# Layer-norm rows multiplied out on VectorE in two halves instead of on GpSimd, and the side steps of windowed attention placed at other units

## The chip, the core and the metric

The kernel runs on one core of one Trainium2 chip. A core has TensorE (PE: matrix products and transposes into PSUM; its weight loads are shown apart as PEld), VectorE (DVE), ScalarE (ACT), GpSimd (POOL) and SyncE (SP, which here only issues DMAs), each with its own instruction stream, executed in order. They meet through semaphores. The metric is the device time of one execution, in microseconds (us). The profile is one execution of the program, recorded by the hardware profiler.

## The reference, cut to what matters

Eight sequences of 512 tokens with 256 features (`x` is 8 x 512 x 256, all in float32) go through a mixture-of-experts layer, a windowed attention layer and the same experts again, each behind a layer norm without weights:

```python
x = x + 0.5 * ffn(layernorm(x))      # 4 groups of 2 experts; a token goes to one group
x = x + attn(layernorm(x))           # 16 heads of 16; windows of 128 rows, stride 64
x = x + 0.5 * ffn(layernorm(x))

def layernorm(x):                    # over the 256 features
    return (x - mean(x)) / sqrt(var(x) + 1e-5)

# attention, for each of the 7 windows of a sequence
scores = q_w @ k_w.T * scale + pos_bias
merged[window] += softmax(scores) @ v_w      # overlapping windows, then divided by counts
attn = merged @ Wo + bo
# routing of the ffn: the group with the largest sigmoid(x @ macro_w) is taken
```

So each sequence needs two normalised copies during the attention stage: one of the attention's input (for q, k and v), and one of the attention's result (for the router of the second expert layer).

## The kernel before

The program has three stages after each other. Stage one routes all tokens of the first expert layer and runs it over 35 tiles of 128 sorted rows (to about 510 us of the span). Stage two is the attention, from about 544 to 1143 us. Stage three is the second expert layer, with 35 tiles again.

**Stage two** is what the change touches. Its loop is written out by hand as `batch(b, par, first_, last)`, once on each engine. A batch is one sequence and has 28 units (`UNITS`): 7 windows (n) times 4 groups of 4 heads (q), unit u = 4n + q. In unit u each engine does:

- TensorE: `scores` of unit u + 2 (L1110), then `turn` of unit u (four transposes of the probabilities, L937), then `values` of unit u - 1 (L1137), and in every fourth unit (u % 4 == 2) `factors` (L1148, which needs GpSimd's `rexp`).
- VectorE: `biased` of unit u + 2 (four instructions L1583, each with the row minimum), `copy_pt` of unit u (L1602), and once per window the reciprocal `inverse` (L1609) and the product `weigh` (L1616).
- ScalarE: the four exponentials of unit u (L892) and once per window `copy_values` (L883).
- GpSimd: once per window, at q == 0, `expand` (L655) and `accumulate` (L641).

The waits that couple them: the exponentials of a unit need its `biased`; `turn` needs the exponentials; `values` needs `copy_pt`; and `scores` of u + 2 need `biased` of u + 1, so that VectorE, when it stops, stops TensorE about two units later.

**Side steps.** Beside the units, and inside the same in-order streams, run the small pieces of two pipelines, placed by the tables `SIDE` (batches 0 to 6) and `SIDE_LAST` (batch 7): a step named at unit u is executed by its engine at the end of unit u, by ScalarE at the end of unit u + 2.

- The *prep* pipeline makes q, k and v of batch b + 1: `stats0`, `stats1` (VectorE, L1297, two tiles each), `norm` (GpSimd: eight small operations ending in the power -0.5, L671), `normal` (GpSimd: four instructions L679 that write the tile `xa`), `turn_prep` (TensorE, eight transposes of `xa`, L937), `copy_prep` (ScalarE, L788), then `k0`, `k1`, `q0`, `q1` (TensorE L1076; ScalarE takes the high half, VectorE the low half) and `v0` to `v3` (L1084, L876).
- The *route* pipeline takes the attention result of batch b - 1: `o0` to `o3` (TensorE L1097), `add0` to `add3` (VectorE L1622), `r_stats0` to `r_stats3`, `r_norm`, `r_normal` (GpSimd again, same functions as above), `turn_route` (TensorE), `copy_route` (ScalarE), `logits0`, `logits1` (TensorE L951), `exp_logits`, `pick0`, `pick1` (VectorE), `choose0`, `choose1` (GpSimd), `rank` (TensorE), `rank_base` (VectorE), `place` and `scatter` (GpSimd; four indirect DMAs, L580, about one us each on that engine).

Each GpSimd step stands in GpSimd's stream in the order of the units, so `expand` of a unit that is a multiple of four stands ahead of the side steps of that unit and behind those of the units ahead of it. TensorE's `turn_prep` and `turn_route` wait for the semaphore `xa_ready`, four counts each, and everything behind them on TensorE waits with them. Batches 1 to 6 are two batches per pass of a hardware loop, so there is a loop edge in front of batches 1, 3, 5 and 7.

`normalise` (L1276) is VectorE's own version of `normal`. It already exists in the program before: stage one and the start and end of stage two use it on all four tiles.

## Time and profile before

| | |
|---|---|
| time, median of 3 runs (lowest, highest) | 1531.36 us (1530.24, 1532.25) |
| the profiled execution's own time | 1527.01 us |
| its span | 1525.0 us |
| busy in the span: TensorE, VectorE, ScalarE, GpSimd | 79%, 57%, 43%, 27% |
| attention stage, 544 to 1143 us | 599 us |
| the same, per batch, middle of the stage | 75 to 81 us |

The profiled execution took 2.0 us more than its span, and 4.3 us less than the median. Busy shares are averages over three stages that have different limits, so the numbers that matter come from views of the attention stage alone.

### The profile page before, as it was taken

What the parts mean: (1) busy time and instruction counts of PE and PEld (TensorE: products, weight loads), DVE (VectorE), ACT (ScalarE), POOL (GpSimd) and SP (SyncE); (2) the same over time, 40 slices, a digit from 0 to 9 for tenths busy, and PEclk for the clock granted to TensorE, in tenths of its full rate; (3) what the DMA queues carried; (4) which work ended last, traced back from release to release, by engine and by line L of the source; (5) the groups of instructions that cost most, each with busy time, mean ns of one, the idle gap of its engine ahead of it and who ended that gap; (6) DMA issues with size and microseconds to landing.
All of it is one profiled execution on the core that took longest, in us unless ns stands there. A gap on an engine that the chain in (4) does not pass through costs nothing.

```text
span 1525.0 us, 32769 instructions
## 1 busy us (share of the span) xinstructions
PE 1211.7 (79%) x8327; PEld 805.1 (53%) x8328; DVE 861.8 (57%) x3459; ACT 653.2 (43%) x2354; POOL 412.3 (27%) x632
## 2 busy tenths in 40 slices
PE   4422599999999369887787878787773899999996
PEld 4422366666666235555555555555452466666664
DVE  5689544444444448766666766777753344444442
ACT  1105322232232159766667766677750222222221
POOL 3322211111111222445444545454542011111111
PEclk9999999999999669978888988898975899999998
DMA  9600452000000334222313131313006121000000
GB/s 299 232 27 23 151 180 59 20 14 14 14 17 21 106 67 105 58 48 65 70 61 74 61 74 59 76 59 75 29 29 248 49 59 49 14 14 14 17 14 14
DMA packets 64028, 102.18 MB, mean 67 GB/s; under 512 B 8816, under 2 KB 42736, under 8 KB 63152
## 3 DMA queue, kind: packets, MB, share of 16 engines
q1 hardware_dynamic: 57104, 82.14, 18.6%
q0 software_dynamic: 6816, 18.81, 3.5%
q8 instruction: 43, 0.70, 0.2%
q14 instruction: 65, 0.53, 0.1%
HBM read 58.26 MB, written 36.36 MB: 62 GB/s over the span
## 4 chain that ended last, share of the span: by engine, by line
PE 52%; DVE 11%; POOL 11%; issue 10%; ACT 4%; DMA 2%; POOLq 1%; DVEq 0%; SPq 0%; ACTq 0%
PE bank L986 25%; PE bank L937 8%; PE bank L1004 8%; PE bank L1076 4%; POOL xa L679 3%; DVE w_all L1583 3%; DVE hb L1412 2%; ACT sl L803 2%; POOL sorted_rows L580 2%; PE bank L1137 2%; ACT w_all L892 2%; PE bank L1110 2%; DVE w_all L1602 1%; PE bank L951 1%; PE bank L1148 1%
## 5 line engine op out<-in xcount | busy, mean ns | idle before, releaser
L892 ACT ACTIVATE w_all<-w_all 128x128 f32<-128x128 f32 x896 | 348.2, 390 | 133.7 <-DVE w_all L1583 132.9
L986 PE MATMUL bank<-w_all,xt 128*128 x1680 | 390.3, 383 | 11.9 <-DVE xt L1424 3.5
L1583 DVE CUSTOM_DVE_ANT_0 w_all<-bank,w_all 128x128 f32<-128x128 f32 x896 | 205.3, 285 | 191.4 <-PE bank L1110 176.9
L986 PEld LDWEIGHTS bank<-w_all,xt 128*128 128x128 f16 x1680 | 165.0, 98 | 196.4 <-issue 36.6
L1412 DVE SCALAR_TENSOR_TENSOR hb<-bank,ew,sl 128x512 f32<-128x512 f32 x140 | 105.0, 750 | 207.2 <-ACT sl L803 207.2
L1004 PE MATMUL bank<-w_all,ht 128*128 x1680 | 206.2, 273 | 1.2 <-DVE yt L1437 1.2
L803 ACT ACTIVATE sl<-bank,back 128x512 f32<-128x512 f32 x140 | 95.9, 685 | 238.6 <-PE bank L986 238.6
L1004 PEld LDWEIGHTS bank<-w_all,ht 128*128 128x128 f16 x1680 | 164.2, 98 | 19.4 <-issue 1.7
L937 PE MATMUL bank<-ident,w_all 128*128 128x128 f32 x896 | 157.7, 304 | 16.6 <-ACT w_all L892 10.8
L892 ACT ACTIVATION_READ_ACCUMULATOR w_all<-w_all 128x1 f32 x896 | 167.6, 187 | 0.0
L937 PE MATMUL bank<-ident,xa 128*128 128x128 f32 x192 | 44.8, 410 | 144.7 <-DVE xa L1276 85.5
L1602 DVE COPY w_all<-bank 128x512 f32<-128x512 f32 x224 | 153.7, 686 | 6.9 <-PE bank L937 6.9
L937 PEld LDWEIGHTS bank<-ident,w_all 128*128 128x128 f32 x896 | 119.7, 158 | 36.2 <-ACT w_all L892 25.7
L807 ACT ACTIVATE xt<-bank 128x256 f16<-128x256 f32 x70 | 26.9, 384 | 245.9 <-PE bank L937 245.9
L1424 DVE SCALAR_TENSOR_TENSOR xt<-bank,xt 128x256 f16<-128x256 f32 x70 | 29.8, 425 | 159.6 <-ACT xt L807 159.6
L655 POOL TENSOR_SCALAR w_all<-w_all 128x256 f32<-128x256 f32 x56 | 52.0, 928 | 234.9 <-DVE w_all L1609 234.4
L594 POOL DMA_INDIRECT mid<-yt,yidx x35 | 33.7, 962 | 301.3 <-DVE yt L1437 301.3
L594 POOL DMA_INDIRECT out<-yt,yidx x35 | 33.6, 960 | 300.2 <-DVE yt L1437 291.2
L937 PEld LDWEIGHTS bank<-ident,xa 128*128 128x128 f32 x192 | 35.9, 214 | 149.2 <-POOL xa L679 55.2
L1430 DVE TENSOR_TENSOR ht<-bank,ht 128x512 f16<-128x512 f32 x140 | 95.3, 680 | 0.6 <-ACT ht L812 0.6
L937 PE MATMUL bank<-ident,hb 128*128 128x128 f32 x560 | 84.1, 273 | 0.0
L812 ACT CAST ht<-bank 128x512 f16<-128x512 f32 x140 | 81.5, 582 | 2.1 <-PE bank L937 2.1
(221 smaller groups left out, 1682.7 us busy)
## 6 DMA issues: line engine op xcount, KB each, us to landing
big<-sorted_rows SPq DMA_DIRECT2D x70, 130.5 KB, 2.1
saved<-w_all SPq DMA_DIRECT2D x16, 512.0 KB, 2.8
w_all<-saved SPq DMA_DIRECT2D x4, 2048.0 KB, 14.7
big<-spread SPq DMA_DIRECT2D x48, 128.0 KB, 5.0
w_all<-mid SPq DMA_DIRECT2D x9, 512.0 KB, 3.6
big<-in_L_attn_hidden_states SPq DMA_DIRECT2D x8, 512.0 KB, 4.3
w_all<-in_L_ffn_gate_w SPq DMA_DIRECT2D x8, 512.0 KB, 11.0
w_all<-in_L_ffn_up_w SPq DMA_DIRECT2D x8, 512.0 KB, 10.4
```

What stands on the lines that cost most here:

```text
L594: pool.indirect_dma_start(dst, bass.IndirectOffsetOnAxis(ap=yidx[:, 0:1], axis=0), yt[:], None).then_inc(y_scattered, 16)
L803: nc.scalar.activation(sl[:, e], bank[2 * e][:], ACT.Silu, scale=back[:, 0:1]).then_inc(silu_done, 1)
L812: nc.scalar.copy(ht[:, e, 0], bank[4 + e][:]).then_inc(ht_high, 1)
L892: a = nc.scalar.activation(prob[:, u % NB, h], sbias[:, u % NB, h], ACT.Exp, bias=nmax[:, u % NB, h:h + 1], scale=-1.0, accum_out=rsum[:, ...
L937: return nc.tensor.transpose(dst, src, ident[:])
L986: mm = nc.tensor.matmul(bank[2 * e + w][:], xt[:, hx, c, :], flat(gu16[:, bass.ds(g * E + e, 1), w, hw, c, :]), start=(i == 0), stop=(i == ...
L1004: mm = nc.tensor.matmul(bank[6][:, 0:D], ht[:, e, hh, f * P:(f + 1) * P], flat(d16[:, bass.ds(g * E + e, 1), hw, f, :]), start=(e == 0 and ...
L1076: mm = nc.tensor.matmul(bank[6 + m][:], w[:, c, m * P:(m + 1) * P], xnt[:, c, :], start=(c == 0), stop=(c == DC - 1))
L1412: nc.vector.scalar_tensor_tensor(out=hb[:, e], in0=bank[2 * e + 1][:], scalar=ew[:, e:e + 1], in1=sl[:, e], op0=ALU.mult, op1=ALU.mult).th ...
L1430: nc.vector.tensor_tensor(ht[:, e, 1], bank[4 + e][:], ht[:, e, 0], ALU.subtract).then_inc(ht_ready, 1)
L1583: i = nc.vector.tensor_tensor_reduce(out=sbias[:, u % NB, h], in0=bank[u % 2][:, h * W:(h + 1) * W], in1=nbias[:, head(u, h)], scale=1.0, ...
L1602: nc.vector.tensor_copy(pt_s[:, u % 2], bank[2 + u % 2][:]).then_inc(pt_ready, 1)
```

## The change

`normal` goes away on GpSimd. The small steps of the norm (`norm`) stay there. VectorE gets `norm0`, `norm1` and `r_norm0`, `r_norm1`, each of which calls the existing `normalise` on two of the four tiles. The tables change: `stats0` and `stats1` share unit 0 with `norm`; `turn_prep` and all steps behind it stand one unit earlier; `r_norm` stands two units earlier than it did, at unit 14; `turn_route` stands one unit earlier, and so do the steps behind it; `scatter` goes from unit 27 to unit 25, with `place`. In the last batch (`SIDE_LAST`) `r_norm` is one unit earlier, at 11; `turn_route` to `place` are one unit later (`turn_route` at 15), and `scatter` stays at 22.

```diff
-        SIDE = {0: ("stats0",),
-                1: ("stats1", "norm"),
-                2: ("normal",),
-                5: ("turn_prep", "copy_prep", "residual"),
-                6: ("k0", "high_k0"),
...
-                17: ("v3", "copy_v3", "r_normal"),
-                19: ("turn_route", "copy_route"),
...
-                27: ("scatter",)}
+        SIDE = {0: ("stats0", "stats1", "norm"),
+                2: ("norm0",),
+                3: ("norm1",),
+                4: ("turn_prep", "copy_prep"),
+                5: ("k0", "high_k0", "residual"),
...
+                16: ("v3", "copy_v3", "r_norm0"),
+                17: ("r_norm1",),
+                18: ("turn_route", "copy_route"),
...
+                25: ("rank_base", "place", "scatter")}
@@
-            def normal(k, src, mean, rstd):
-                pool.wait_ge(xnt_psum, k * DC + OPEN)
-                pool.sem_inc(piece_open, 1)
-                for t in range(TB):
-                    pool.tensor_scalar(xa[:, t, :], src[:, t, 0:D], mean[:, t:t + 1], rstd[:, t:t + 1],
-                                       ALU.subtract, ALU.mult).then_inc(xa_ready, 1)
@@
+                        if s in ("norm0", "norm1"):
+                            normalise(prep_use(b + 1), xb, mean_b[:], ln_t[:, 4, :], int(s[-1]))
+                        if s in ("r_norm0", "r_norm1"):
+                            norm_route(route_use(b - 1), stage, int(s[-1]))
```

**VectorE, units 2 and 3 of a middle batch.** Before, between the copies of units 2 and 3 there are only the four score instructions (shown here from the copy of unit 2 on):

```order
L1602 COPY w_all<-bank2 128x512 [waits pv_done,pt_psum]
L1576 REGISTER_ALU
L1583 ISA w_all<-bank1,w_all 128x128 [waits s_done,p_ready]
L1583 ISA w_all 128x1
L1583 ISA w_all<-bank1,w_all 128x128
L1583 ISA w_all 128x1
L1583 ISA w_all<-bank1,w_all 128x128
```

After, in the same place, the first two tiles stand behind a wait for `rstd_ready`, and `biased` of unit 5 behind them:

```order
L1590 COPY w_all<-bank2 128x512 [waits pv_done,pt_psum]
L1260 REGISTER_ALU
L1262 ISA [waits rstd_ready]
L1264 TENSOR_SCALAR xa<-w_all,mean_b,ln_t 128x256 [waits xnt_psum]
L1264 TENSOR_SCALAR xa<-w_all,mean_b,ln_t 128x256
L1564 REGISTER_ALU
L1571 ISA w_all<-bank1,w_all 128x128 [waits s_done,p_ready]
```

What moved: two normalising instructions and their wait are now between the copy of unit 2 and the scores of unit 5 (the other two stand likewise at the end of unit 3).

**GpSimd, from the route norm to the next `expand`.** Before, in batch 1, the norm follows `expand` of unit 16, and the four tiles follow the norm:

```order
L671 TENSOR_TENSOR stage<-ln_t,mhalf 128x4 [waits p_norm_step]
L306 REGISTER_ALU
L749 ISA [waits p_norm_step]
L749 COPY stage<-token_no 128x4
L676 ISA
L679 TENSOR_SCALAR xa<-stage 128x256 [waits xnt_psum]
L679 TENSOR_SCALAR xa<-stage 128x256 x3
L651 REGISTER_ALU
L655 TENSOR_SCALAR w_all<-w_all 128x256 [waits rinv_ready,rb_done]
```

After, the norm is followed by the `expand` instructions of units 16 and 20:

```order
L670 TENSOR_TENSOR stage<-ln_t,mhalf 128x4 [waits p_norm_step]
L306 REGISTER_ALU
L739 ISA [waits p_norm_step]
L739 COPY stage<-token_no 128x4
L650 REGISTER_ALU
L654 TENSOR_SCALAR w_all<-w_all 128x256 [waits rinv_ready,rb_done]
L640 TENSOR_TENSOR ctxt1<-ctxt1,w_all 128x2x128 [waits acc_done,ct_ready]
L650 REGISTER_ALU
L654 TENSOR_SCALAR w_all<-w_all 128x256 [waits rinv_ready,rb_done]
L640 TENSOR_TENSOR ctxt1<-ctxt1,w_all 128x2x128 [waits acc_done,ct_ready]
```

What moved: the norm is ahead of both `expand` instructions, not between them, and the four `xa` rows are gone.

**TensorE, at `turn_route`.** Before, the transposes of `xa` follow the values of unit 18, in unit 19:

```order
L1137 MATMUL bank5<-w_all,va1 32x128 [waits pt_ready]
L1137 MATMUL bank5<-w_all,va1 32x128 x3
L1202 REGISTER_ALU [waits res_ready]
L941 ISA [waits v_ready]
L937 MATMUL bank6<-ident,xa 128x128 [waits xa_ready]
L937 MATMUL bank6<-ident,xa 128x128 x3
L937 MATMUL bank7<-ident,xa 128x128 x4
```

After, they stand one unit earlier, behind the `factors` of unit 18:

```order
L1132 REGISTER_ALU
L1136 MATMUL bank4<-ident,w_all 128x128 [waits vsum_ready,rexp_ready]
L1136 MATMUL bank4<-ident,w_all 128x128
L1190 REGISTER_ALU [waits res_ready]
L929 ISA [waits v_ready]
L925 MATMUL bank6<-ident,xa 128x128 [waits xa_ready]
L925 MATMUL bank6<-ident,xa 128x128 x3
L925 MATMUL bank7<-ident,xa 128x128 x4
```

What moved: one unit of scores, turns and values is now behind `turn_route` that was ahead of it; the waits are the same ones.

## Rows read from the trace of the kernel before

**Rows 1.** The page: busy time by engine; shares of the chain that ended last.

```profile
PE 1211.7 (79%) x8327; PEld 805.1 (53%) x8328; DVE 861.8 (57%) x3459; ACT 653.2 (43%) x2354; POOL 412.3 (27%) x632
...
PE 52%; DVE 11%; POOL 11%; issue 10%; ACT 4%; DMA 2%; POOLq 1%; DVEq 0%; SPq 0%; ACTq 0%
```

**Rows 2.** Windows: stretch, length, busy us of PE, PEld, DVE, ACT, POOL, granted clock, DMA.

```profile
774.00:851.00 77.00, 63.48 (x506) 42.66 (x505) 54.23 (x296) 54.19 (x247) 36.86 (x64) 0.87 0.25 65
...
784.00:800.00 16.00, 16.00 (x113) 9.34 (x113) 12.10 (x60) 11.29 (x47) 1.53 (x2) 1.00 0.12 38
...
820.00:829.00 9.00, 9.00 (x79) 7.21 (x77) 5.02 (x30) 5.67 (x25) 1.54 (x2) 0.79 0.01 3
```

**Rows 3.** Waits of TensorE in the attention stage: total us, times, longest.

```profile
PE bank L937 <- POOL xa L679: 59.2, 14, 7.5
...
PE bank L1148 <- POOL w_all L655: 14.8, 7, 4.4
```

**Rows 4.** Timeline (start, us, engine, line, operation), GpSimd, route norm in batch 3.

```profile
811.28 0.21 POOL L663 TENSOR_TENSOR ln_t<-stats 128x4 f32<-128x4 f32 x1
...
813.27 1.04 POOL L671 TENSOR_TENSOR stage<-ln_t,mhalf 128x4 f32<-128x4 f32 x1
...
814.81 4.85 POOL L679 TENSOR_SCALAR xa<-stage 128x256 f32<-128x256 f32 x4
```

**Rows 5.** Timeline, TensorE, batch 4 from `turn_prep` to the end of `turn_route`.

```profile
856.47 1.10 PE L937 MATMUL bank<-ident,xa 128*128 128x128 f32 x8 [2.90 <-POOL xa L679]
...
860.78 0.38 PE L1110 MATMUL bank<-big,w_all 96*128 96x256 f16 x2
...
887.08 0.38 PE L1110 MATMUL bank<-big,w_all 96*128 96x256 f16 x2
888.73 0.38 PE L1110 MATMUL bank<-big,w_all 96*128 96x256 f16 x2
...
895.40 1.97 PE L937 MATMUL bank<-ident,xa 128*128 128x128 f32 x8 [5.49 <-POOL xa L679]
897.16 0.63 PE L1110 MATMUL bank<-big,w_all 96*128 96x256 f16 x2
```

**Rows 6.** Timeline, TensorE, end of `turn_route` in batch 3.

```profile
821.47 0.63 PE L1110 MATMUL bank<-big,qs 96*128 96x256 f16 x2
```

**Rows 7.** Timeline, GpSimd, from the choice of batch 3 to `normal` in batch 4.

```profile
832.54 0.19 POOL L687 COPY seen<-seen 128x4 f32<-128x4 f32 x1 [6.75 <-DVE oh L1291]
...
841.70 1.12 POOL L580 DMA_INDIRECT sorted_rows<-stage,pos  x1 [1.10 <-issue]
...
846.67 0.94 POOL L655 TENSOR_SCALAR w_all<-w_all 128x256 f32<-128x256 f32 x1
...
850.13 1.04 POOL L671 TENSOR_TENSOR ln_t<-ln_t,mhalf 128x4 f32<-128x4 f32 x1
851.57 4.85 POOL L679 TENSOR_SCALAR xa<-w_all,mean_b,ln_t 128x256 f32<-128x256 f32 x4 [0.40 <-POOL ln_t L671]
```

**Rows 8.** Timeline, TensorE, `factors` in unit 2 of batch 4.

```profile
847.66 1.17 PE L1148 MATMUL bank<-ident,w_all 128*128 128x128 f32 x4 [2.03 <-POOL w_all L655]
```

**Rows 9.** Groups in the attention stage: busy us, mean ns, idle before; VectorE, then ScalarE.

```profile
L1583 DVE CUSTOM_DVE_ANT_0 w_all<-bank,w_all 128x128 f32<-128x128 f32 x894 | 204.8, 285 | 172.3 <-PE bank L1110 157.8 <-ACT w_all L892 7.5 <-issue 4.5
L1602 DVE COPY w_all<-bank 128x512 f32<-128x512 f32 x224 | 153.7, 686 | 6.9 <-PE bank L937 6.9
...
L892 ACT ACTIVATE w_all<-w_all 128x128 f32<-128x128 f32 x896 | 348.2, 390 | 133.7 <-DVE w_all L1583 132.9
```

**Rows 10.** Timeline, VectorE, at the start of stage two.

```profile
509.58 1.38 DVE L1276 TENSOR_SCALAR xa<-w_all,mean_b,ln_t 128x256 f32<-128x256 f32 x4 [1.16 <-POOL ln_t L571]
...
511.27 1.22 DVE L1571 TENSOR_SCALAR w_all<-w_all 128x2048 f32<-128x2048 f32 x1
```

**Rows 11.** Timeline, GpSimd: the power of the prep norm in batches 1 and 6.

```profile
613.91 1.04 POOL L671 TENSOR_TENSOR ln_t<-ln_t,mhalf 128x4 f32<-128x4 f32 x1
...
1003.64 1.04 POOL L671 TENSOR_TENSOR ln_t<-ln_t,mhalf 128x4 f32<-128x4 f32 x1
```

**Rows 12.** Timeline, TensorE, batch 7: `turn_route`, and the first logits behind it.

```profile
1108.39 1.94 PE L937 MATMUL bank<-ident,xa 128*128 128x128 f32 x8 [7.49 <-POOL xa L679]
...
1112.13 1.88 PE L951 MATMUL bank<-wr,sl 128*128 128x12 f32 x8
```

More of the change, by code:

```diff
@@ L346, in macaron_kernel @@
                      10: ("add3", "r_stats2"),
-                     11: ("r_stats3",),
-                     12: ("r_norm",),
-                     13: ("r_normal",),
-                     14: ("turn_route", "copy_route"),
-                     15: ("logits0",),
-                     16: ("logits1", "exp_logits"),
-                     17: ("pick0",),
-                     18: ("pick1", "choose0"),
-                     19: ("choose1",),
-                     20: ("rank",),
-                     21: ("rank_base", "place"),
-                     22: ("scatter",)}
-        PREP = ("stats0", "stats1", "norm", "normal", "turn_prep", "copy_prep", "k0", "k1", "high_k0",
+                     11: ("r_stats3", "r_norm"),
+                     13: ("r_norm0",),
+                     14: ("r_norm1",),
+                     15: ("turn_route", "copy_route"),
+                     16: ("logits0",),
+                     17: ("logits1", "exp_logits"),
+                     18: ("pick0",),
+                     19: ("pick1", "choose0"),
+                     20: ("choose1",),
+                     21: ("rank",),
+                     22: ("rank_base", "place", "scatter")}
+        PREP = ("stats0", "stats1", "norm", "norm0", "norm1", "turn_prep", "copy_prep", "k0", "k1", "high_k0",
                 "high_k1", "low_k0", "low_k1", "q0", "q1", "high_q0", "high_q1", "low_q0", "low_q1", "v0", "v1", "v2", "v3",
@@ L741, in batch @@
                             norm(prep_use(b + 1), mean_b[:], ln_t[:, 4, :])
-                        if s == "normal":
-                            normal(prep_use(b + 1), xb, mean_b[:], ln_t[:, 4, :])
                         if s == "residual":
@@ L749, in batch @@
                             pool.tensor_copy(stage_i[:, :, C_TOK], tok).then_inc(tok_put, 1)
-                        if s == "r_normal":
-                            normal(route_use(b - 1), stage, stage[:, :, C_MEAN], stage[:, :, C_RSTD])
                         if s == "choose0":
```

35 lines of the change are left out of this document (17 added, 18 removed).

## The prediction

> **What bounds the kernel now.** I read the page's shares first [rows 1]: no engine is over 79% busy, and GpSimd, at 27%, holds as much of the last-ended chain (11%) as VectorE at 57%. That points to waits behind few GpSimd instructions. The windows of the attention stage say the same [rows 2]: in a round of 77 us VectorE and ScalarE are busy 54 us each and TensorE 63, so none of them is full. The granted clock is 0.87 there: 1.00 from 784 to 800, where TensorE has no gap, and 0.79 from 820 to 829, behind a long wait (the two levels are 1.2 and 2.4 GHz, so the mean is a mixture).
>
> The waits of TensorE then name the place [rows 3]. It stood 59.2 us, 14 times, before transposing `xa`, for the four GpSimd instructions L679. The second is 14.8 us before `factors`, for `expand` (L655).
>
> I describe a middle round by three marks: **R**, the end of the prep norm's power; **T**, the end of `turn_route`; **X**, the start of `choose0`, when the chosen group comes from VectorE. From batch 3 to batch 4 they are T = 821.47 [rows 6], X = 832.54, R = 850.13 + 1.04 = 851.17 [rows 7], and the next T = 897.16 [rows 5]. So T to X is 11.1 us, X to R 18.6, R to T 46.0; together 75.7. The mean of the five rounds from batch 1 to batch 6 is (1003.64 - 613.91) / 5 = 77.95 [rows 11]; the others are longer by loop edges and stretches at the lower clock.
>
> X to R is GpSimd alone, nearly without a gap [rows 7]: choice and place to 841.7, four scatters to 846.7, `expand`, `accumulate` and norm to 851.2. `normal` then runs from 851.57 to 856.42, and TensorE, which had waited 2.90 us, transposes from 856.47 [rows 5]. The same in the route half: the norm could start only behind `expand` of unit 16, at 811.28, and `normal` ran from 814.81 to 819.66 [rows 4]; TensorE waited about 5.5 us in front of it (5.49 in batch 4 [rows 5]).
>
> **Part 1: the tiles on VectorE.** Four tiles cost GpSimd 4.85 us [rows 4, 7]. VectorE's four take 1.38 us [rows 10], about 0.41 for one and 0.325 for each further start, so a half is 0.73 us. Removed from GpSimd are 2 x 4.85 = 9.7 us per batch; VectorE gets 4 x 0.73 = 2.9 us. At 54 of 77 us busy [rows 2] it has room in the mean, but not everywhere. A unit costs it four score instructions at 0.285 us whose starts lie 0.21 apart (0.92 us) and a copy of 0.69 [rows 9], near 1.55; ScalarE's four exponentials take 4 x 0.39 = 1.56 [rows 9]. So `norm0` or `r_norm0` makes a unit of some 2.3 us out of one of 1.55. I take 0.5 us per batch as visible, between 0 (TensorE is the later one in those units) and 2.9 (all on the path).
>
> A rule of the Trainium skill could speak against this part. First the rows: the instruction L1571 goes over 2048 elements in 1.22 us, about 1.7 elements per ns, while L1276 starts a tile of 256 elements every 0.325 us, some 0.8 per ns [rows 10], too slow to tell a fast mode from fixed cost. The Trainium skill (SBUF — State Buffer, Who interferes with whom) says that `tensor_scalar` from SBUF to SBUF can use both ports of VectorE and then shuts GpSimd out for the whole instruction. By that rule each half could hold up GpSimd by at most its own 0.73 us, 2.9 us per batch at worst; in units 2 and 3, GpSimd has nothing queued, so it would leave my sum as it is. No run here shows it yet.
>
> **Part 2: the route half, R to T.** `r_stats3` is now in unit 14 and `r_norm` there too, ahead of `expand` of unit 16. The norm lasts 813.27 + 1.04 - 811.28 = 3.0 us [rows 4]; `r_norm0` comes two units (over 4 us) later, so it should find `rstd` ready. `r_norm1` in unit 17 ends about when TensorE is through `factors` of unit 18. The 5.5 us go, and the transposes run at the higher clock (1.10 us as in the first line of rows 5, not 1.97; 0.9 less). What is late next is VectorE's 0.5 us.
>
> **Part 3: the prep half.** Here the new wait matters. `norm0` waits for R in VectorE's stream, with `biased` of unit 5 queued behind it, so ScalarE's exponentials of unit 5 and TensorE's `scores` of unit 6 are held too. VectorE will be there some 4 us ahead of R, since GpSimd's chain X to R is still 18.6 us, and the units have become faster. From R I add: `norm0` 0.8, `biased` 0.92, copy 0.6, `weigh` 0.33, `norm1` 0.73, so `xa` is whole at R + 3.4 (before: 856.42, R + 5.25). Then `biased` of unit 6 0.92, its exponentials 1.56, `copy_prep` 1.1 on ScalarE: `k0` starts at R + 7.0 and ends at R + 8.9. Before, `k0` ended with its unit at 860.78 [rows 5], R + 9.6, with one unit more done.
>
> From there to the last step `v3` the work is as before: 860.78 to 887.08 is 26.3 us [rows 5]; with one `factors` more inside (0.44) it is 26.7, to R + 35.6. Before, 10.1 us followed, 887.08 to 897.16. After, there is a unit without a step (1.65, as from 887.08 to 888.73 [rows 5]), then scores, turn, values and `factors` of unit 18 (1.65 again), `turn_route` at 0.95, and no wait: T = R + 35.6 + 4.25 = R + 39.9, with some slack 40.1. So **R to T shrinks from 46.0 to about 40.1**.
>
> **Part 4: T to X to R.** The same steps stand at the same distances, T to X 11.1. ScalarE must do the exponentials of unit 20 before `copy_route`, about 1 us later than now; TensorE's logits run at the higher clock, about 1 us less. X to R is one queue of GpSimd work: `choose1` goes ahead of `expand` of unit 24, the scatter directly behind `place`, but the instructions are the same 18.6 us. Moving the scatter costs GpSimd nothing and opens no gap. `expand` of the next batch still waits for the four scatters, and TensorE's `factors` of unit 2 (waited 2.03 us [rows 8]) for it; being one unit later in the count it will wait 1 us or less, inside the time that the chain takes anyway.
>
> So that round goes from 75.7 to about 69.8. The mean round was 2.2 us longer, from loop edges and the lower clock; VectorE's wait leaves TensorE without work for 3 us or so before `k0`, so part of this stays. I take 71.0, **7.0 us less per round, 35 us over five rounds**.
>
> **Part 5: the ends.** Batch 0 has a prep half at the lower clock: 2 us. Batch 6 has its own R to T: 6 us. In batch 7 TensorE waited 7.49 us before `turn_route`, and the logits behind it ran at half clock, 1.88 us a piece [rows 12] against about 1.0; with the norm at unit 11 both go, and the step stands one unit later: 9 us in all, between 6 and 11. The last normalisation, stage one and stage three are as they were.
>
> The sum is 35 + 2 + 6 + 9 = 52 us of 1527.0. The median of the runs is 4.3 us above the profiled execution, in no stage that I can name, so I take it off the median: 1531.4 - 52 = **1479.4 us**. For SyncE nothing is added; `xa_ready`, which lets it load the next batch, comes about 1.8 us sooner.
>
> **The rivals.**
> *The prep half gives its gain back.* `norm0`'s wait stops three engines where `turn_prep` stopped one. If the whole of `turn_prep`, `k0` and `k1` then runs at the lower clock (1.9 us more for each k product, since a product lasts 1.9 us at full clock) and a copy is late by 1 us, a round loses 3 of its 7: 5 x 4 + 2 + 5 + 7 = 34, so 1498 us. For it speaks the clock of 0.79 in [rows 2]; against it, that batch 4 waited 2.03 and then 2.90 us [rows 5, 8] and its `k0` still ended 3.4 us after the transposes.
> *The clock comes back altogether.* If the other rounds lose their extra 2.2 us too and VectorE's 2.9 us hide fully, a round is 68: 5 x 10 + 2 + 7 + 10 = 69, so 1462 us. For: the 5.5 us waits are the long ones. Against: the loop edges stay.
> *Slower.* VectorE's in-order waits become the bound on both sides: `r_norm0` also comes ahead of its `rstd`, because `r_stats3` is late, and each wait costs its length and a refill of the pipeline. It decides from 11 us of new waiting per batch on (6 of the route half, 5 of the prep half); at 13, six batches lose 12 us: 1543. Against it: 4 us between `r_stats3` and `r_norm0` for a norm of 3.0.
> *Nothing of it takes effect.* The order of the instructions shows that it does; a wait for `xa` elsewhere that takes its place is in the first rival.
>
> **How the numbers follow.** Forecast 0.58, first rival 0.22, second 0.13, slower 0.05, no difference 0.02. A measurement of this kernel tells about 0.2%, 3 us, from no change. So faster is 0.93, same 0.02, slower 0.05. The range reaches over the first rival and to the second: 1462 to 1504, wider above than the rival since 2.9 us of VectorE on the path for seven batches (17 us beyond my 0.5) would give 1496.
>
> **What the profile would show.** TensorE's wait for `xa` before `turn_route` gone (from 5.5 to under 0.5 us) in every batch: if not, part 2 is wrong. VectorE waiting for GpSimd's power at `norm0`, 3 to 4 us in batches 2 to 6; `xa` whole 3.4 us after R and `k0` starting at R + 7. Rounds from R to R near 71, with X to R still 18 to 19 us. If rounds are under 69 the chain through GpSimd has become shorter than I think; if over 74, another wait has taken the place, and I would look at ScalarE's `copy_prep` and `copy_route`, and at VectorE in units 14 to 18.

## The result, and the profile after

| | before | after |
|---|---|---|
| median of 4 runs each (lowest, highest) | 1530.8 us (1528.13, 1532.25) | 1479.69 us (1477.36, 1480.61) |
| ratio, 95% interval | | 0.9666 [0.9648, 0.9684] |
| the profiled execution's own time, its span | 1527.01, 1525.0 | 1479.03, 1477.3 |
| mean granted clock | 0.916 | 0.931 |

The changed kernel is 3.3% faster, 51.1 us by the medians and 47.7 us by the spans. Medians here are of fast executions; one of the four of a kernel further down (the new places with GpSimd writing all tiles) was slow, 1603.07 us at a granted clock of 0.818, and is left out. The page's busy times and the shares of its last-ended chain answer to [rows 1]:

```profile
PE 1196.8 (81%) x8327; PEld 790.6 (54%) x8328; DVE 878.3 (59%) x3515; ACT 650.7 (44%) x2354; POOL 344.9 (23%) x576
...
PE 54%; DVE 13%; issue 8%; ACT 7%; POOL 6%; DMA 2%; DVEq 0%; POOLq 0%; SPq 0%; ACTq 0%
```

GpSimd lost 67.4 us of work and VectorE gained 16.5. GpSimd's share of the chain fell from 11% to 6%, ScalarE's rose from 4% to 7%; that last number is the first trace of what the prediction missed.

TensorE's waits in the attention stage (total us, times, longest) answer to [rows 3]. The 59.2 us for `xa` from GpSimd are gone:

```profile
PE bank L1125 <- DVE w_all L1590: 22.0, 34, 2.1
...
PE bank L1136 <- POOL w_all L654: 12.9, 13, 2.8
...
PE bank L939 <- ACT sl L776: 8.9, 8, 1.3
PE bank L925 <- DVE xa L1264: 8.9, 8, 5.6
PE bank L1064 <- ACT xnt L776: 6.8, 7, 1.6
```

Of the 8.9 us for `xa` from VectorE, 5.6 are the last normalisation, which the change leaves as it was. New are the waits for ScalarE's two kinds of copy: `sl` (`copy_route`) before the logits, `xnt` (`copy_prep`) before `k0`; the same view of the kernel before has neither. The wait for VectorE's `copy_pt`, now the longest in total, stood between the two lines of [rows 3], so the wait at `factors` was the third there, and not the second, as the prediction has it:

```profile
PE bank L1137 <- DVE w_all L1602: 16.8, 33, 1.1
```

The marks R, T and X of the prediction, read from the timelines of GpSimd and TensorE, as means over the five rounds from the T of batch 1 to the T of batch 6 (us):

| kernel | T to X | X to R | R to T | round |
|---|---|---|---|---|
| before | 11.54 | 18.98 | 46.90 | 77.42 |
| after | 12.54 | 18.78 | 40.76 | 72.08 |

From the R of batch 1 to the R of batch 6 it was 77.95 before [rows 11] and is (973.22 - 613.04) / 5 = 72.04 now, from these two powers on GpSimd (start and duration):

```profile
612.00 1.04 POOL L670 TENSOR_TENSOR ln_t<-ln_t,mhalf 128x4 f32<-128x4 f32 x1
...
972.18 1.04 POOL L670 TENSOR_TENSOR ln_t<-ln_t,mhalf 128x4 f32<-128x4 f32 x1
```

**The route half.** GpSimd in batch 3, which answers to [rows 4]: the norm no longer stands behind `expand` of unit 16, and no tile follows it.

```profile
788.12 0.21 POOL L662 TENSOR_TENSOR ln_t<-stats 128x4 f32<-128x4 f32 x1 [2.80 <-DVE stats L1285]
...
790.08 1.04 POOL L670 TENSOR_TENSOR stage<-ln_t,mhalf 128x4 f32<-128x4 f32 x1
...
792.12 1.12 POOL L654 TENSOR_SCALAR w_all<-w_all 128x256 f32<-128x256 f32 x1 [0.56 <-DVE w_all L1597]
```

`r_norm0` starts 0.67 us after that power, without a wait, and TensorE transposes the route tiles without a wait, at the higher clock (before: [rows 5, 6]). The first row is VectorE's, the others TensorE's:

```profile
791.79 0.64 DVE L1264 TENSOR_SCALAR xa<-stage 128x256 f32<-128x256 f32 x2
```

```profile
794.84 1.04 PE L925 MATMUL bank<-ident,xa 128*128 128x128 f32 x8
795.71 0.39 PE L1098 MATMUL bank<-big,qs 96*128 96x256 f16 x2
...
798.05 1.06 PE L939 MATMUL bank<-wr,sl 128*128 128x12 f32 x8 [1.16 <-ACT sl L776]
...
800.42 1.88 PE L939 MATMUL bank<-wr,sl 128*128 128x12 f32 x8
```

The last two of these rows are the logits. The first waits 1.16 us for ScalarE, and the second runs at half clock. Before, in batch 3, they had no wait and took 1.23 and 1.06 us:

```profile
823.48 1.23 PE L951 MATMUL bank<-wr,sl 128*128 128x12 f32 x8
...
825.66 1.06 PE L951 MATMUL bank<-wr,sl 128*128 128x12 f32 x8
```

**The prep half.** VectorE in batch 4, at `norm0` and `norm1`: the new wait of 3.54 us, to be seen against [rows 7], where GpSimd did this work.

```profile
826.41 0.73 DVE L1264 TENSOR_SCALAR xa<-w_all,mean_b,ln_t 128x256 f32<-128x256 f32 x2 [3.54 <-POOLq L672]
...
828.84 0.73 DVE L1264 TENSOR_SCALAR xa<-w_all,mean_b,ln_t 128x256 f32<-128x256 f32 x2
```

TensorE there, from the values of unit 3 to the end of `k0` (before: the first rows of [rows 5]):

```profile
828.65 0.43 PE L1125 MATMUL bank<-w_all 128*32 128x128 f32 x8 [2.05 <-DVE w_all L1590]
829.62 1.43 PE L925 MATMUL bank<-ident,xa 128*128 128x128 f32 x8 [0.55 <-DVE xa L1264]
...
833.36 3.78 PE L1064 MATMUL bank<-xnt,w_all 128*128 128x512 f32 x4 [0.45 <-ACT xnt L776]
836.93 0.45 PE L1098 MATMUL bank<-big,w_all 96*128 96x256 f16 x2
```

The windows (columns as in [rows 2]) of the round, of the stretch with the late logits, and of `k0`:

```profile
755.90:826.20 70.30, 61.03 (x522) 40.68 (x519) 55.63 (x298) 53.60 (x247) 27.44 (x56) 0.93 0.28 72
```

```profile
800.40:806.00 5.60, 5.60 (x40) 4.11 (x36) 3.48 (x18) 3.67 (x18) 1.53 (x2) 0.50 0.00 0
...
833.40:837.00 3.60, 3.60 (x5) 1.35 (x6) 0.00 (x0) 1.46 (x8) 2.57 (x2) 0.50 0.00 0
```

TensorE is now busy 61.0 of 70.3 us. In both short stretches it has no gap at all and a granted clock of 0.50, the level of 1.2 GHz, and both follow stretches in which it had stood: 2.35 us busy of 3.4 ahead of the first, 1.40 of 4.0 from 826 to 830 ahead of the second.

### The profile page after: what moved, and what is told of

It reads as the page before. It is cut to its first block, busy times and chain, and to the rows that moved or that the text cites. A ratio compares the mean times of both kernels' runs of the same rounds, so it can differ in the third digit from the quotient of the medians.

```text
span 1477.3 us, 32777 instructions
## 1 busy us (share of the span) xinstructions
PE 1196.8 (81%) x8327; PEld 790.6 (54%) x8328; DVE 878.3 (59%) x3515; ACT 650.7 (44%) x2354; POOL 344.9 (23%) x576
## 3 DMA queue, kind: packets, MB, share of 16 engines
q0 software_dynamic: 6816, 18.81, 3.6%
## 4 chain that ended last, share of the span: by engine, by line
PE 54%; DVE 13%; issue 8%; ACT 7%; POOL 6%; DMA 2%; DVEq 0%; POOLq 0%; SPq 0%; ACTq 0%
PE bank L974 26%; PE bank L992 9%; PE bank L925 7%; PE bank L1064 4%; DVE w_all L1571 4%; ACT w_all L880 4%; PE bank L1085 2%; PE bank L1125 2%; POOL sorted_rows L579 2%; DVE hb L1400 2%; ACT sl L791 2%; DVE w_all L1590 2%; PE bank L1098 1%; PE bank L939 1%; DVE xa L1264 1%
## 5 line engine op out<-in xcount | busy, mean ns | idle before, releaser
L974 PE MATMUL bank<-w_all,xt 128*128 x1680 | 389.3, 382 | 12.1 <-DVE xt L1412 3.6
L925 PE MATMUL bank<-ident,xa 128*128 128x128 f32 x192 | 36.3, 351 | 88.9 <-DVE xa L1264 88.7
L925 PEld LDWEIGHTS bank<-ident,xa 128*128 128x128 f32 x192 | 29.5, 183 | 92.1 <-DVE xa L1264 57.5
## 6 DMA issues: line engine op xcount, KB each, us to landing
w_all<-saved SPq DMA_DIRECT2D x4, 2048.0 KB, 14.8
w_all<-in_L_ffn_gate_w SPq DMA_DIRECT2D x8, 512.0 KB, 10.9
```

The costliest lines, as they stand in the source:

```text
L925: return nc.tensor.transpose(dst, src, ident[:])
L974: mm = nc.tensor.matmul(bank[2 * e + w][:], xt[:, hx, c, :], flat(gu16[:, bass.ds(g * E + e, 1), w, hw, c, :]), start=(i == 0), stop=(i == ...
```

## The experiments

Twelve kernels, each timed beside the kernel before on the same chip (its medians were 1530.8, 1533.5, 1532.2 and 1532.2 us in the four sets of runs), so kernels of different sets are compared by their ratio to it as well. The marks of all are in one table further down.

### Which part of the change does it?

**VectorE's halves at the old places.** The changed kernel, with the tables of before:

```diff
-                2: ("normal",),
+                2: ("norm0",),
+                3: ("norm1",),
...
-                17: ("v3", "copy_v3", "r_normal"),
+                17: ("v3", "copy_v3", "r_norm0"),
+                18: ("r_norm1",),
```

> VectorE normalises in halves as in the change, but every side step stands where it stood before (norm0 at 2, norm1 at 3, r_norm at 16, r_norm0 at 17, r_norm1 at 18, turn_prep at 5, turn_route at 19, scatter at 27). Theory: a round is set by the chain through GpSimd's norms, and the route norm stays behind expand of unit 16. So the prep half gains nothing (0 to 1 us worse), the route half gains 2 to 2.5 us of its 5.5: rounds of 75 to 77 us, 1515 us in all (1508 to 1525). Rival, the 9.7 us per batch taken off GpSimd are the gain wherever the steps stand: within 10 us of the changed kernel, 1480 to 1490.

Measured: 1513.82 us, 0.9892 [0.9857, 0.9927]. A third of the gain. The reason stands on GpSimd (`expand`, then the norm's power) and on VectorE behind it:

```profile
802.21 0.92 POOL L657 TENSOR_SCALAR w_all<-w_all 128x256 f32<-128x256 f32 x1 [7.21 <-DVE w_all L1600]
...
805.66 1.04 POOL L673 TENSOR_TENSOR stage<-ln_t,mhalf 128x4 f32<-128x4 f32 x1
```

```profile
806.89 0.73 DVE L1267 TENSOR_SCALAR xa<-stage 128x256 f32<-128x256 f32 x2 [3.03 <-POOLq L675]
```

With `r_norm` behind `expand` of unit 16, `r_norm0` comes 3.03 us too early and stops VectorE with the copies and scores of the units queued behind it. TensorE's wait for `xa` (59.2 us) is gone, but more than half of it came back under another name: the wait for `copy_pt` grew from 16.8 to 49.7 us.

```profile
PE bank L1128 <- DVE w_all L1593: 49.7, 41, 3.1
```

**The new places, GpSimd still writes all tiles** (`normal` at unit 2; `r_normal` at unit 15, ahead of `expand` of unit 16):

```diff
-                15: ("v2", "copy_v2"),
-                16: ("v3", "copy_v3", "r_norm0"),
-                17: ("r_norm1",),
+                15: ("v2", "copy_v2", "r_normal"),
+                16: ("v3", "copy_v3"),
```

> The tables of the change, but GpSimd normalises all four tiles (normal at 2; r_normal at 15, in batch 7 at 12). Theory: most of the gain is the earlier route norm. xa of the route is then whole about 1.6 us after TensorE comes for it, and expand of unit 16 comes 4.9 us later, which factors of unit 18 waits for: T about 3 us later than in the change, prep half about equal. 1498 us (1490 to 1506). Rival, the engine is what counts: the gain is mostly lost, 1520 us or more.

Measured: 1512.25 us, 0.9884 [0.9841, 0.9927]; my expectation missed by 14 us. GpSimd's four tiles are in time for `turn_route`, but 4.84 us of them now stand ahead of `expand`, and TensorE's `factors` wait for that instead. GpSimd, then TensorE:

```profile
804.66 4.84 POOL L675 TENSOR_SCALAR xa<-stage 128x256 f32<-128x256 f32 x4
809.49 0.92 POOL L651 TENSOR_SCALAR w_all<-w_all 128x256 f32<-128x256 f32 x1
```

```profile
810.47 0.71 PE L1144 MATMUL bank<-ident,w_all 128*128 128x128 f32 x4 [3.08 <-POOL w_all L651]
```

In the stage `factors` wait 31.1 us, against 14.8 before [rows 3], and 28.4 us of waits for `xa` remain. So each part alone gives 17 to 19 us and both together 51. GpSimd has two things to deliver around unit 16, the norm's result and `expand`. The places alone deliver the one late, VectorE alone the other; only together are both in time.

**VectorE writes the route tiles only**, GpSimd the prep tiles, at the new places:

```diff
-                2: ("norm0",),
-                3: ("norm1",),
+                2: ("normal",),
```

> The changed kernel with its new places, except that the prep tiles are written by GpSimd again (four instructions at unit 2, as in the kernel before); VectorE writes the route tiles only. Nothing is left out. Theory (the prediction's part 3: VectorE's halves make the prep tiles whole at R + 3.4, where GpSimd's four make them whole at R + 5.25, but VectorE's wait is gone with them): transposes at R + 5.3, k0 ends at about R + 9.5 against R + 8.9 at the higher clock; the next round's route half is as in the changed kernel; a round of 71.5 to 73.5, in all 1475 to 1486. Rival A (VectorE's wait at norm0 gave the prep half's gain back): the time falls below 1472. Rival B (GpSimd's 4.85 us push expand and TensorE's factors back, as where GpSimd did all tiles at the new places): R to T over 43 us, 1490 to 1505.

Measured: 1483.39 us, 0.9661 [0.9611, 0.9710] (the interval of this set is wide). Its median lies 3.7 us above that of the changed kernel; by ratio the two can't be told apart. R to T is 42.2 us against 40.8. TensorE stands before `turn_prep` as long as VectorE stood at `norm0`:

```profile
834.92 1.97 PE L933 MATMUL bank<-ident,xa 128*128 128x128 f32 x8 [3.72 <-POOL xa L677]
...
838.64 1.98 PE L1072 MATMUL bank<-xnt,w_all 128*128 128x512 f32 x4
```

From R = 829.63 the `k0` starts at R + 9.0 and not at R + 7.1. So, at the new places, the prep half on VectorE is worth at most a few us in all. Going from the second kernel of this series to this one, moving only the route tiles to VectorE, is worth 29 us by the medians and 34 by the ratios.

### What does the wait at `norm0` cost?

**Two more powers on GpSimd, ahead of the scatter, or in its idle time.** The same two instructions (2.02 us), their result unused, first in the chain from X to R, then at unit 5:

```diff
                             pool.wait_ge(tok_put, b)
+                            for i in range(2):
+                                pool.tensor_tensor(junk[:, i], topk_eps[:], mhalf[:], ALU.pow)
                             scatter(b
```

> The changed kernel with two more power operations (about 1.04 us each, into a tile that nobody reads) on GpSimd directly ahead of each scatter in the loop. Theory, the queue X to R sets the round: each round longer by 2.1 us, five rounds and the step from batch 6 to 7, 10 to 13 us: 1491 us, and VectorE's wait at norm0 longer by about 2 us each. Rival, the units set the pace and VectorE's wait of 3.5 us is slack: 1480 us.

> The same two power operations on GpSimd, at unit 5 behind the residual, outside the queue X to R. Theory: GpSimd stands idle there for over 5 us, so nothing changes: 1478 to 1482 us. Rival, any work on GpSimd costs its length: 1491 us.

Measured: 1483.05 us, 0.9678 [0.9644, 0.9712] in the chain, and 1475.13 us, 0.9633 [0.9598, 0.9669] beside it. The place is worth 7.9 us, for equal work. The first expectation missed: in the chain the powers were to cost 10 to 13 us, and they cost 3.4 against the changed kernel. Beside it the time came 3 us under its expected range. A round needs 2.02 us more of GpSimd, and X to R grew by 1.26 us in the rounds into batches 2, 4 and 6 (18.2 to 19.5), as did VectorE's wait (3.5 to 4.8). The rest went into the gap that GpSimd otherwise has before its first indirect DMA, `[1.10 <-issue]` in the changed kernel (as in [rows 7]):

```profile
815.86 2.02 POOL L750 TENSOR_TENSOR junk<-topk_eps,mhalf 128x4 f32<-128x4 f32 x2 [0.18 <-POOL pos L708]
818.06 1.11 POOL L580 DMA_INDIRECT sorted_rows<-stage,pos  x1 [0.18 <-issue]
```

In the rounds across a loop edge `expand` waits for VectorE anyway, and X to R hardly grew. Three rounds of 1.26 us are 3.8, near the 3.4 measured. That the kernel with the powers beside is 4.6 us faster than the changed kernel itself, with work added, is not explained by its queues; the intervals of the two ratios overlap, so it may be no difference. In its trace T to X is shorter (11.69 against 12.54), with the clock at 1.00 all the way from T to X in two of six rounds and in none of the changed kernel's. Why is open, and it is the measure of how far 4 us can be argued here.

**The prep norm one batch ahead.** Statistics and small steps at units 19 and 20 of the batch before, so that only `norm0` and `norm1` remain at units 2 and 3:

```diff
-        SIDE = {0: ("stats0", "stats1", "norm"),
...
-                19: ("logits0",),
-                20: ("logits1", "exp_logits"),
+                19: ("logits0", "e_stats0"),
+                20: ("logits1", "exp_logits", "e_stats1", "e_norm"),
```

> The changed kernel, except that the statistics and the small steps of the prep norm of a batch are done one batch ahead, in units 19 and 20, so that GpSimd's norm (some 4 us with its statistics' wait) no longer stands between the scatters and norm0. Nothing is left out. Theory (GpSimd's queue from the choice to the power, 18.2 to 19.7 us in the changed kernel, is what norm0 waits for, and a round is T to X + X to R + R to T): the queue then ends at expand of unit 0, norm0 finds its rstd ready, the wait of 3.5 us at norm0 in batches 2, 4 and 6 and of 0.8 in 1, 3 and 5 goes, a round loses 2 to 3.5 us, the total 10 to 20: 1460 to 1470. Rival (once the route waits are gone the units themselves, scores to values, pace the round, and the VectorE wait lies beside them): within 3 us of the changed kernel's 1479.7.

Measured: 1464.04 us, 0.9562 [0.9537, 0.9587], 1.0% or 16 us better than the changed kernel. VectorE's waits at `norm0` in the rounds are gone, and a round is 68.97 us, 3.1 less. Of this, 0.8 us lie in T to X and 2.3 between X and the next T. So the wait was on the path: GpSimd's queue set the time of `norm0`. (The edit also takes VectorE's statistics out of unit 0, which no run separates from it.)

**Both prep halves at unit 3**, so that the scores of unit 5 go ahead of the wait:

```diff
-                2: ("norm0",),
-                3: ("norm1",),
+                3: ("norm0", "norm1"),
```

> The changed kernel, with norm0 and norm1 both at the end of unit 3, so that the score instructions of unit 5 go ahead of VectorE's wait and not behind it. Nothing is left out. Theory (the price of the wait is what is queued behind it: scores, exponentials and TensorE's unit 6): one unit of VectorE's work, 1.55 us, goes under the wait; xa is whole at R + 1.5 to 2.3 and not R + 3.35; a round loses 1 to 2 us, the total 6 to 12: 1468 to 1474. Rival (the step k0, not xa, is what comes next, and it stands behind unit 5 anyway): within 3 us of 1479.7.

Measured: 1468.99 us, 0.9581 [0.9560, 0.9601]. The wait in batch 4 is 0.69 us, since VectorE has one unit of its work to do ahead of it:

```profile
823.06 1.38 DVE L1263 TENSOR_SCALAR xa<-w_all,mean_b,ln_t 128x256 f32<-128x256 f32 x4 [0.69 <-POOLq L671]
```

In that batch `xa` is whole 1.6 us after R, where it was 3.35, and R to T fell from 40.76 to 39.06 in the mean; another 0.5 us of the round lie in T to X. This one entry of the table is worth 11 us by the medians, 13 by the ratios: what an in-order wait costs here is set by the work that stands behind it.

### What does the lower clock cost?

**TensorE kept busy during the wait**: 24 transposes of a constant tile in unit 3, behind a wait for `placed`, their result unused.

```diff
+                    if u == 3 and not last:
+                        if not first_:
+                            pe.wait_ge(placed, b - 1 + OPEN)
+                        for i in range(24):
+                            transpose(bank[6][:, 0:P], ones[:])
```

> The changed kernel, with 24 transposes of a constant tile added on TensorE in unit 3 of batches 0 to 6, where it stands without work while VectorE waits at norm0; their result is used nowhere. Theory (k0 at the lower clock, 3.8 us in batches 4 and 5 and 1.9 elsewhere, is what the wait costs beyond its length): the granted clock stays up behind the wait, k0 takes 1.9 us in every batch, T comes 1.5 to 2 us earlier in two or three batches: 1474 to 1478. Rival A (TensorE's added work, about 2.6 us a batch, is on its path): 1485 to 1498. Rival B (the clock falls for something that 3 us of work don't mend): 1479 to 1483 with k0 still at 3.8.

Measured: 1473.47 us, 0.9615 [0.9595, 0.9635]: some 6 to 8 us faster than the changed kernel with 2.84 us (in one batch 3.47) more of TensorE's work in each of seven batches. The filler in batch 4, and `k0` behind it, now at the higher clock:

```profile
819.88 2.84 PE L925 MATMUL bank<-ident,ones 128*128 128x128 f32 x24
...
825.12 1.09 PE L925 MATMUL bank<-ident,xa 128*128 128x128 f32 x8 [0.55 <-DVE xa L1269]
```

```profile
828.86 1.98 PE L1064 MATMUL bank<-xnt,w_all 128*128 128x512 f32 x4 [1.63 <-ACT xnt L776]
```

```profile
822.00:830.00 8.00, 5.05 (x46) 3.58 (x45) 6.20 (x33) 5.71 (x26) 3.09 (x4) 1.00 0.29 94
```

`k0` takes 1.98 us in all six batches, where two of them took 3.78. Only part of the gain is there, though: `k0` now waits 1.3 to 1.6 us for `copy_prep` in each, and R to T fell by 0.35 us only. T to X fell by 1.3 us: the wait of 1.16 us at the logits is still in every round, but the second logits step ran at half clock in two of six rounds and not in all. Why filler in unit 3 should help there this run doesn't tell. The kernel with the powers beside shows a shift of the same kind without any work for TensorE, so this larger part of the gain is not shown to come from the filler.

### What made T to X longer?

**ScalarE's `copy_route` one unit earlier in its stream.** The edit moves `copy_route` alone (the expectation names `copy_prep` beside it, which stayed where it was):

```diff
+                    for s in steps(u - 1, first_, last):
+                        if s == "copy_route":
+                            copy_xnt(route_use(b - 1), xnt_r)
                     for s in steps(u - 2, first_, last):
-                        if s == "copy_route":
-                            copy_xnt(route_use(b - 1), xnt_r)
```

> The changed kernel, with ScalarE's side steps one unit earlier in its stream (copy_route and copy_prep ahead of the exponentials of one more unit). Nothing is left out. Theory (T to X grew from 11.1 to 12.3 us since logits0 waits 1.16 us for copy_route, behind one more unit of exponentials): that wait goes, T to X falls by 0.5 to 1.2 us, the round by as much, the total by 3 to 8: 1472 to 1477. Rival (the copy now waits for the transposes in ScalarE's stream and holds up the exponentials behind it): T to X no shorter, 1480 to 1490.

Measured: 1462.47 us, 0.9544 [0.9524, 0.9565]: 17 us faster than the changed kernel, more than twice the upper end of what I expected. The right wait, a wrong price. T to X is 9.94 or 9.95 us in all six rounds; it was 11.7 to 13.0. The logits of batch 3, and the window from T to X:

```profile
792.86 1.06 PE L940 MATMUL bank<-wr,sl 128*128 128x12 f32 x8
...
795.12 1.06 PE L940 MATMUL bank<-wr,sl 128*128 128x12 f32 x8
```

```profile
791.80:801.70 9.90, 8.50 (x94) 5.98 (x91) 8.24 (x47) 8.66 (x43) 1.53 (x3) 1.00 0.26 60
```

Without the wait of 1.16 us the clock stays at 2.4 GHz through the whole stretch, and the second half of the gain is that: no 5.6 us at half clock behind the wait.

The traces of the other kernels separate the two halves. Seven kernels have the new places and `copy_route` unmoved, and wait 1.16 us at the first logits in each of their 42 rounds (batches 1 to 6). In 11 of these rounds the clock stayed at 1.00 from T to X, and T to X was 10.9 to 11.1 us; in the other 31 it was lower for a part, and T to X went up to 13.0. In the three kernels with `copy_route` moved, T to X is 9.9 to 10.3 us in all 18 rounds, 16 of them at 1.00. So the wait itself costs 0.8 to 1.0 us; it makes a fall of the clock likely, not certain, and in the profiled execution of the changed kernel that fell in all six rounds and cost about 1.5 us more in the mean.

**The same edit on the kernel before:**

> The kernel before (GpSimd normalises, old places), with the one edit that was worth 17 us on the changed kernel: ScalarE's copy_route one unit earlier in its stream. Nothing is left out. Theory (the wait of 1.16 us at logits0 was made by the change: before, TensorE's stop ahead of turn_route held the transposes back until ScalarE stood idle, so the copy ran as soon as they were there): nothing to gain, T to X stays near 11, within 4 us of the kernel before. Rival (the copy was late before as well, and the gain is independent of the change): T to X near 10, 8 to 17 us faster than the kernel before.

Measured: 1530.81 us, 0.9991 [0.9972, 1.0011]; T to X 11.51 against 11.54. Nothing, as the theory has it. So this wait didn't exist before: the change made it. ScalarE shows how. Before, it stood idle ahead of the copy, and the copy ran as the transposes came in:

```profile
816.09 0.18 ACT L892 ACTIVATION_READ_ACCUMULATOR w_all<-w_all 128x1 f32 x1
820.86 0.59 ACT L788 COPY sl<-bank 128x512 f32<-128x512 f32 x1 [4.59 <-PE bank L937]
821.72 0.59 ACT L788 COPY sl<-bank 128x512 f32<-128x512 f32 x1 [0.27 <-PE bank L937]
```

After, the transposes are through at 795.7, but ScalarE has the exponentials of a whole unit ahead of the copy:

```profile
795.40 0.40 ACT L880 ACTIVATE w_all<-w_all 128x128 f32<-128x128 f32 x1 [0.44 <-DVE w_all L1571]
...
796.96 1.04 ACT L776 COPY sl<-bank 128x512 f32<-128x512 f32 x2
```

### Do the remedies add up?

**The norm one batch ahead and `copy_route` earlier, together:**

> The changed kernel with two edits together: statistics and small steps of the prep norm one batch ahead (alone 1464.0 us), and ScalarE's copy_route one unit earlier (alone 1462.5). Nothing is left out. Theory (two separate parts of a round, T to X and X through R to k0): the gains add up, T to X 10 us, a round of 67, in all 1446 to 1453. Rival (each of them already leaves TensorE the bound, busy 60 of 69 us with the rest at the lower clock): less than half of the second gain, 1455 to 1462.

Measured: 1453.33 us, 0.9466 [0.9419, 0.9513]. This is just above the expected range: of 32.9 us by the single medians 26.4 came. T to X is 10.3, the round 67.13. The rival left less than half of the second gain; 10.7 of 17.2 us came. Where the rest went no run here separates.

**And `copy_prep` one unit earlier too:**

```diff
+                        if s == "copy_prep":
+                            copy_xnt(prep_use(b + 1))
                     for s in steps(u - 2, first_, last):
```

> As with the two edits together, and ScalarE's copy_prep one unit earlier too. Nothing is left out. Theory (k0 waits 1.63 us for copy_prep, which stands behind one more unit of exponentials, as logits0 did for copy_route): that wait goes, 1 to 1.6 us a round, 6 to 11 us less than the two edits alone: 1438 to 1446. Rival (at unit 4 ScalarE is the later engine and the exponentials behind the copy come late, or TensorE waits elsewhere): within 3 us of the two edits.

Measured: 1441.24 us, 0.9389 [0.9342, 0.9436], 12.1 us less than the two, slightly above the expected gain. `k0` in batch 3, first with the norm one batch ahead alone, then with all three:

```profile
754.57 1.98 PE L1066 MATMUL bank<-xnt,w_all 128*128 128x512 f32 x4 [1.63 <-ACT xnt L778]
```

```profile
746.68 1.98 PE L1067 MATMUL bank<-xnt,w_all 128*128 128x512 f32 x4
```

This kernel computes all that the reference does and beats both: 6.1% below the kernel before, and 2.6% below the changed one by the medians.

All marks, as means over the same five rounds (with the norm one batch ahead R is no longer in the chain, so only T to X and the round are given):

| kernel | T to X | X to R | R to T | round | median us |
|---|---|---|---|---|---|
| before | 11.54 | 18.98 | 46.90 | 77.42 | 1530.8 |
| copy earlier, on before | 11.51 | 19.06 | 46.90 | 77.47 | 1530.81 |
| halves, old places | 10.73 | 19.16 | 45.88 | 75.76 | 1513.82 |
| new places, GpSimd | 10.75 | 19.03 | 46.05 | 75.83 | 1512.25 |
| route tiles only | 11.24 | 18.81 | 42.20 | 72.26 | 1483.39 |
| powers in the chain | 11.77 | 19.61 | 40.13 | 71.51 | 1483.05 |
| after | 12.54 | 18.78 | 40.76 | 72.08 | 1479.69 |
| powers beside | 11.69 | 18.79 | 40.86 | 71.34 | 1475.13 |
| TensorE busy in the wait | 11.22 | 18.41 | 40.41 | 70.04 | 1473.47 |
| both halves at unit 3 | 12.08 | 18.81 | 39.06 | 69.95 | 1468.99 |
| norm one batch ahead | 11.70 | | | 68.97 | 1464.04 |
| `copy_route` earlier | 9.94 | 18.81 | 40.50 | 69.25 | 1462.47 |
| the two together | 10.34 | | | 67.13 | 1453.33 |
| and `copy_prep` earlier | 10.33 | | | 65.65 | 1441.24 |

## Why the prediction was right, point by point

The forecast was 1479.4 us and the median is 1479.69. The mechanism is the one forecast, the route half above all, but the sum behind the number was not as good as that: two errors of some 4 us met, and the close agreement is luck.

- **The base.** The sum of 52 us was taken off the median, 4.3 us above the profiled execution of before. The profiled execution of the changed kernel is 0.7 us below its median. Profile against profile the kernel lost 48.0 us, not 52: the working was about 4 us too large, and the difference between profile and median covered it. That was luck: which way one profiled execution lies from the median nothing in the sum could tell.
- **R to T, forecast 40.1**: 39.85 to 40.05 in four of six batches and 41.9 in the other two; 6.1 us less in the mean where 5.9 was forecast. The mean hides a spread: batch 4, on which the sum was worked, lost only 4.1 us (45.99 to 41.87), while batches 2 and 3 lost 7.4 and 7.7, since their R to T of before was longer than the one taken for all. The wait before `turn_route` is gone in every batch, as part 2 had it.
- **`norm0`'s wait, 3 to 4 us in batches 2 to 6**: 3.56, 3.54 and 3.56 in batches 2, 4 and 6, but only 0.8 in 1, 3 and 5, the rounds across a loop edge, where VectorE itself comes late.
- **`xa` whole at R + 3.4, `k0` from R + 7.0 to R + 8.9**: in batch 4, R = 826.22, `xa` is whole at 829.57 (R + 3.35) and `k0` starts at R + 7.14. It ends at R + 10.7, since it runs at half clock. So it is in batches 4 and 5; in batches 1, 2, 3 and 6 it ends near R + 9.0. This is the 2 us of the two longer R to T.
- **X to R, 18 to 19 us**: 18.2 in the rounds into even batches, 19.6 into odd ones. Moving the scatter changed nothing, as said; GpSimd's instructions from `place` on are the same row.
- **T to X, forecast unchanged: the term that was wrong.** It grew from 11.54 to 12.54 us. Part 4 saw that ScalarE would do `copy_route` "about 1 us later", and cancelled it against logits that would run 1 us faster. The first half measured 1.16 us. The second lay for the most part not in the logits, which in batch 3 took 1.23 and 1.06 us before and had 0.2 us to give, but in the unit ahead of them: from T to the end of that unit it was 2.01 us before and 1.18 after. It came there and was lost again, since one logits step ran at half clock after the change (1.88 us), behind the new wait. In the rounds of other kernels that have this wait and keep the clock, T to X is 10.9 to 11.1 us, so there the cancellation comes out as forecast; what part 4 left out is that TensorE's wait for the late copy can take the clock away. The runs with `copy_route` moved, on both kernels, show that the wait is the change's own product and cost it 17 us.
- **The round, forecast 71.0**: 72.04, so five rounds gave 29.6 us of the forecast 35. Against the 69.8 us that the terms give, T to X is 1.4 longer, X to R 0.2 and R to T 0.7; 1.2 of these 2.3 had been allowed for loop edges and the clock. The missing 1.1 us per round is about what T to X grew by (1.0).
- **The ends.** From R to R, batch 0 gave 2.75 (forecast 2). Batch 6's R to T gave 5.9 (6), and from its T to the X of batch 7 it was 8.8 (9). With 29.6 that is 47.1 of 47.7 us of span.
- **`factors` at unit 2, 1 us or less**: 0.82, 0.81 and 0.82 us in batches 2, 4 and 6 and none in 1, 3 and 5, where batch 4 had waited 2.03 [rows 8]. Over all units the sum is 12.9 us against 14.8 [rows 3].
- **The first rival** (the prep half gives its gain back) happened in part: `k0` ran at half clock in batches 4 and 5 and cost each of them 2 us of R to T, and the transposes ahead of it were slowed in batches 2, 4 and 6 (1.97, 1.43 and 1.65 us against 1.1), but `k1` never was (1.88 us in every batch). At the new places the prep half on VectorE is worth at most a few us of 51; the route half's 29 to 34 us need the new places too, and no run has the prep half alone on VectorE. A loss of 3 us of 7 per round is excluded by 29.6 of 35.
- **The slower rival** asked for `r_norm0` ahead of its `rstd`. That is what the kernel with the old places does, 3.0 to 3.3 us a batch, and it was still 1.1% faster than before, for the wait that it replaced was longer.

**The rule on the port.** In the changed kernel `expand` takes 1.11 to 1.12 us in six places, where one of VectorE's `r_norm0` instructions ran beside it for 0.3 us, and 0.92 to 0.94 in the 49 that met none. With the norm one batch ahead both met for longer, and both were slower, GpSimd's `expand` and VectorE's half:

```profile
812.39 1.31 POOL L654 TENSOR_SCALAR w_all<-w_all 128x256 f32<-128x256 f32 x1
```

```profile
812.19 1.26 DVE L1266 TENSOR_SCALAR xa<-w_all,mean_b,ln_t 128x256 f32<-128x256 f32 x2
```

against 0.93 and 0.73 alone. The Trainium skill (SBUF — State Buffer, Who interferes with whom) says that the second of two such instructions blocks until the first is through. The trace agrees that they hold each other up, at 0.2 to 0.5 us a meeting. It doesn't decide on the word "blocks", since spans on GpSimd are rough, and in one place (at 1062.39) the two overlapped by 0.6 us with `expand` at 0.93; there it was VectorE's half that took longer, 0.92 us. The prediction reckoned with GpSimd held up and not with VectorE. The price in the changed kernel is 6 x 0.19 = 1.1 us of GpSimd's time, and in none of these six places did TensorE's `factors` wait for `expand`, so it left the sum as the prediction said.

## What to carry to other kernels

When a change takes away the wait that stood ahead of a stage, ask for each engine that fed on the pause, not only for the one that waited: ScalarE's copy was in time only because TensorE's stop had left ScalarE idle, and its new lateness of 1.16 us cost a third of the gain again until the copy was moved by one unit. Two repairs that free the same in-order engine can be worth little alone (17 and 19 us here) and all of it together (51), so one part tried alone doesn't show what it is worth. A wait in an in-order stream was cheaper behind the next unit's work than ahead of it: one table entry, both halves at unit 3, gave 11 us.

## What the runs showed of the hardware

- A short wait of TensorE can cost more than its length. A wait of 1.16 us was followed by 5.6 us at a granted clock of 0.50; without it the same stretch was at 1.00 and T to X 2.6 us shorter in the mean. It doesn't follow each time: of 42 rounds with this wait, over seven kernels, the clock stayed at 1.00 from T to X in 11; of 18 without it, in 16.
- Adding 2.84 us of unused transposes per batch to the most loaded engine did not cost time: the kernel was some 6 to 8 us faster. The `k0` behind them ran at full clock in every batch (1.98 us, where two had taken 3.78), which is worth 0.35 us a round in R to T; the rest of the gain is not explained.
- GpSimd's 1.10 us before its first indirect DMA is a gap that other GpSimd work can fill: with 2.02 us of powers ahead of it, it shrank to 0.18, and only 1.26 us of the 2.02 reached the end of the chain.
- An overlap of one 256-element `tensor_scalar` of VectorE with GpSimd's `expand` made the latter 0.19 us longer in six places; in longer meetings VectorE's half went from 0.73 to 0.92 and 1.26 us, and `expand` in the last from 0.93 to 1.31.
